# A selective scan whose products with C are added in pairs on the vector engine before the matrix engine sums them

**Profiler page.** The page is one execution under the profiler, slowest core; times in us unless marked ns, Lnnn a source line. Parts: engine busy times, 40 slices in busy tenths (PEclk is TensorE's granted clock), DMA queues, the critical chain, the costliest instruction groups (busy, mean ns, idle before and its releaser), DMA issues. The chain is left out here.

```text
span 2714.5 us, 32005 instructions
## 1 busy us (share of the span) xinstructions
PE 2218.4 (82%) x8079; PEld 1148.7 (42%) x8080; DVE 1450.7 (53%) x2391; ACT 1066.3 (39%) x3031; POOL 604.2 (22%) x630
## 2 busy tenths in 40 slices
PE   2877788989997999999888989997899817888870
PEld 0332244544443444444444544443555414444430
DVE  3499866767486476766756767486333310111116
ACT  1454235444373444445535444363433402222210
POOL 0144322323122132331222323122001040000006
PEclk8798899999898999998999999898999958999995
DMA  7344321333321223443221333320100057211127
GB/s 282 107 145 155 129 71 55 124 117 136 129 101 41 71 93 110 140 142 109 78 73 56 123 117 138 127 101 36 43 32 32 18 222 249 86 54 54 54 69 221
DMA packets 109714, 287.77 MB, mean 106 GB/s; under 512 B 14160, under 2 KB 15696, under 8 KB 107360
## 3 DMA queue, kind: packets, MB, share of 16 engines
q1 hardware_dynamic: 104416, 269.00, 28.4%
q0 software_dynamic: 5120, 16.78, 1.9%
HBM read 242.87 MB, written 42.88 MB: 105 GB/s over the span
## 5 line engine op out<-in xcount | busy, mean ns | idle before, releaser
L1438 POOL TENSOR_TENSOR hc<-st,bcr 128x512 f32<-128x512 f32 x256 | 360.8, 1409 | 1088.9 <-DVE st L1147 933.9
L1147 DVE TENSOR_TENSOR_SCAN st<-dA,dBu 128x512 f32<-128x512 f32 x256 | 342.8, 1339 | 31.7 <-ACT dA L836 1.3
L492 PE MATMUL ps<-hc,ident 128*128 128x512 f32 x512 | 293.7, 667 | 63.3 <-POOL hc L1438 38.9
L454 PE MATMUL ps<-wring,xT 128*128 128x512 f32 x768 | 344.1, 598 | 1.6 <-ACT xT L920 1.6
L454 PE MATMUL ps<-wring,attnT 128*128 128x512 f32 x640 | 280.9, 594 | 11.6 <-DVE attnT L1173 6.3
L1782 DVE TENSOR_TENSOR hmid<-gact,ps 128x352 f32<-128x352 f32 x39 | 20.3, 521 | 378.2 <-ACT gact L1710 319.4
L454 PEld LDWEIGHTS ps<-wring,xT 128*128 128x128 f32 x768 | 144.5, 191 | 181.9 <-issue 179.8
L674 PE MATMUL ps<-kv,qT 128*128 128x512 f32 (+3 forms) x512 | 186.2, 483 | 38.2 <-ACT prob L969 36.6
L836 ACT ACTIVATE dA<-dtv,a_neg 128x512 f32<-128x512 f32 x256 | 184.8, 726 | 64.5 <-DVE st L1147 64.5
L449 PE MATMUL ps<-ident,prob 128*128 128x128 f32 x1280 | 198.6, 284 | 13.8 <-ACT prob L969 7.1
L1142 DVE TENSOR_TENSOR dBu<-du,bcr 128x512 f32<-128x512 f32 x256 | 203.4, 794 | 8.5 <-DVE qrot L1272 2.3
(11 more groups left out here) (186 smaller groups left out, 3020.2 us busy)
## 6 DMA issues: line engine op xcount, KB each, us to landing
bcr<-bc_scratch SPq DMA_DIRECT2D x256, 512.0 KB, 3.6
wring<-in_qw SPq DMA_DIRECT2D x16, 1024.0 KB, 5.1
wring<-in_ow SPq DMA_DIRECT2D x16, 1024.0 KB, 6.2
wgu<-in_wgu SPq DMA_DIRECT2D x8, 1408.0 KB, 7.0
slot_scratch<-x SPq DMA_DIRECT2D x1, 9984.0 KB, 32.1
xin<-slot_scratch SPq DMA_DIRECT2D x39, 256.0 KB, 2.7
y_scratch<-yo SPq DMA_DIRECT2D x39, 256.0 KB, 2.0
wring<-in_kvw SPq DMA_DIRECT2D x8, 1024.0 KB, 8.5
```

The costliest lines, as they stand in the source:

```text
L454: last = mm(dst, lhs(k), rhs(k), start=(k == 0), stop=(k == n - 1))
L492: ya_ps.by(mm(ps[:, 7, :], ident[:], hc[:, i % RING, :], start=(n == 0), stop=(n == NS - 1)))
L1147: scan_ok.by(nc.vector.tensor_tensor_scan(st[:, i % RING, :], dA[:, i % AHEAD, :], dBu[:, i % 2, :], 0.0, ALU.mult, ALU.add))
L1438: hc_ok.by(tt(hc[:, i % RING, :], st[:, i % RING, :], bcr[:, i % RING, 1, :], ALU.mult))
```

**Starting point.**

- median of 3 runs: 2713.73 us (2709.68 to 2719.19)
- the profiled execution: 2716.32 us, span 2714.5 us
- TensorE (PE), whole span: 2218.4 us busy, 82%
- VectorE (DVE), whole span: 1450.7 us busy, 53%
- products with the identity (L492), two passes each: 512 passes, 293.7 us
- first attention of the first sequence, 106 to 322 us: PE 160.34 us, DVE 207.97 us of 216
- a second attention with slots, 454 to 692 us: PE 219.34 us, DVE 164.65 us of 238
- a later first attention, 726 to 845 us: PE 106.11 us, DVE 89.32 us of 119

**Computes.**

```python
def step(state, inp):
    d, b, c, u = inp
    dA = jnp.exp(d[..., None] * A)
    state = state * dA + (d * u)[..., None] * b[:, None, :]
    y = jnp.einsum('bdn,bn->bd', state, c)
    return (state, y)
_, ys = jax.lax.scan(step, state0, (dt_t, B_t, C_t, u_t))
y = jnp.moveaxis(ys, 0, 2)
y = y + D[None, :, None] * x
```

**Change tried.** VectorE gets a new operation, `pair(m)`: it waits for the products `hc` of steps 2m and 2m+1 and adds the first into the second. VectorE issues it in slot 2m+2, behind that slot's scan; the last one stands behind all slots. TensorE multiplies only the sum by the identity, in slot 2m+3. GpSimd's next use of a buffer waits for `pair` or for TensorE, as the buffer demands.

```diff
+PAIR = 2
-        ya_ps = signal("ya_ps", STEPS)
+        ya_ps = signal("ya_ps", STEPS // PAIR)
+        pair_ok = signal("pair_ok", STEPS // PAIR)
 # TensorE
-                def add(i):
-                    c, n = divmod(i, NS)
+                def add(m):
+                    c, n = divmod(PAIR * m, NS)
                     if n == 0:
                         if c:
                             wait1(y_fin, c)
                         else:
                             wait1(dtp_out, NC)
-                    wait1(hc_ok, i + 1)
-                    ya_ps.by(mm(ps[:, 7, :], ident[:], hc[:, i % RING, :], start=(n == 0), stop=(n == NS - 1)))
+                    wait1(pair_ok, m + 1)
+                    ya_ps.by(mm(ps[:, 7, :], ident[:], hc[:, (PAIR * m + 1) % RING, :], start=(n == 0), stop=(n == NS - PAIR)))
 
                 def slot(i):
                     if i is None:
                         return
-                    c, n = divmod(i, NS)
-                    if c == 0 or n < 2 or n > 3:
-                        if i >= 2:
-                            add(i - 2)
-                    elif n == 3:
-                        for k in range(2):
-                            add(NS * c + k)
+                    if i % PAIR and i >= 3:
+                        add((i - 3) // PAIR)
 
                 def end():
-                    add(STEPS - 2)
-                    add(STEPS - 1)
+                    add(STEPS // PAIR - 1)
 # VectorE
                 def finish(c):
-                    wait1(ya_ps, NS * (c + 1))
+                    wait1(ya_ps, NS // PAIR * (c + 1))
...
+                def pair(m):
+                    wait1(hc_ok, PAIR * (m + 1))
+                    even, odd = PAIR * m % RING, (PAIR * m + 1) % RING
+                    pair_ok.by(tt(hc[:, odd, :], hc[:, odd, :], hc[:, even, :], ALU.add))
...
                     scan_ok.by(nc.vector.tensor_tensor_scan(st[:, i % RING, :], dA[:, i % AHEAD, :], dBu[:, i % 2, :], 0.0,
                                                             ALU.mult, ALU.add))
+                    if i and i % PAIR == 0:
+                        pair(i // PAIR - 1)
...
+                pair(STEPS // PAIR - 1)
                 finish(NC - 1)
 # GpSimd
-                        wait1(ya_ps, i - RING + 1)
+                        wait1(ya_ps if (i - RING) % PAIR else pair_ok, (i - RING) // PAIR + 1)
```

More of the change, by code:

```diff
@@ L1157, in slot, with first_attention @@
                         finish(c - 1)
-                return taps, absolute, fold, inputs, finish, slot
-            def first_attention(wait, wait1, r, steps_of, slot, finish):
+                return taps, absolute, fold, inputs, pair, finish, slot
+            def first_attention(wait, wait1, r, steps_of, slot, pair, finish):
                 step = stepper(vs1, wait1)
@@ L1239, in second_attention @@
                 step = stepper(vs2, wait)
-                taps, absolute, fold, inputs, finish, slot = mixer(wait, wait1, r + 1)
+                taps, absolute, fold, inputs, pair, finish, slot = mixer(wait, wait1, r + 1)
                 def rotate(src, t, cos, sin):
@@ L1396, in _ @@
             wait, wait1 = waits(v, fixed(-1))
-            taps, absolute, fold, inputs, finish, slot = mixer(wait, wait1, 0)
+            taps, absolute, fold, inputs, pair, finish, slot = mixer(wait, wait1, 0)
             for c in range(NC):
@@ L1403, in _ @@
             inputs(0)
-            first_attention(wait, wait1, 0, lambda u: unit_steps(u, False), slot, finish)
+            first_attention(wait, wait1, 0, lambda u: unit_steps(u, False), slot, pair, finish)
             assert vs1.n == V_STEPS1 and vsm.n == V_STEPSM, (vs1.n, vsm.n)
@@ L1409, in _ @@
                 second_attention(wait, wait1, b, True)
-                taps, absolute, fold, inputs, finish, slot = mixer(wait, wait1, b + 1)
-                first_attention(wait, wait1, b + 1, lambda u: unit_steps(u, True), slot, finish)
+                taps, absolute, fold, inputs, pair, finish, slot = mixer(wait, wait1, b + 1)
+                first_attention(wait, wait1, b + 1, lambda u: unit_steps(u, True), slot, pair, finish)
             restart()
```

**Estimate beforehand.** It took VectorE to bound the first sequence's first attention and TensorE the second attentions, with waits for additions in gaps and heads. 26 + 28 + 17 − 17 = +54 us gave 2767; it predicted 2765 us, range 2725 to 2808.

**Effect.** Change in run time: +3.4%.

The changed kernel takes 2806.32 us (median; 2803.27 to 2812.79), the kernel before 2713.15: it is slower, with a ratio of 1.0344 and a 95% interval of [1.0318, 1.037].

The account below looks back on a forecast made before the run.

Parts of the forecast that it names:

- VectorE sets the end in the first attention of the first sequence: First sequence's first attention: VectorE, busy 207.97 of 216 us, gets 32 additions at 0.86 us, +26 us; saved products return nothing.
- TensorE waits in the gaps for an addition one slot ahead: Second attentions' gaps: TensorE waits 3.1 us twice in a gap, +4.5 net; over all gaps +28 us.
- The clock: Risk named without a size: longer idling could lower TensorE's granted clock and cost more.
- The last gap: Second attentions: the three last gaps, without rotations, save 1.7 us each.
- The heads: the step that failed: Second attentions' heads: TensorE's odd-slot product begins 0.9 us later, partly absorbed; 0.4 us on each of 42 heads, +17 us.
- Later first attentions give back 17 us: Later first attentions: TensorE busy 106.11 of 119 us; 30 products saved, of which two thirds count, −17 us.
- The case for faster: Gaps and heads: VectorE's additions come in time for TensorE, saving 48 us, 2666 us; chance of faster 0.09.

**Why the prediction was right in its direction and too small in its size.**

The forecast was 2765 us (2725 to 2808). Measured were 2806 us, just inside the range, with a loss of 93 us instead of 52. That it is inside owes something to luck: some 13 us were gained back where the change does nothing.

**The main cause.** The loss lies in the three second attentions that carry scan steps of the next sequence: 321.8, 321.9 and 321.9 us became 350.6, 350.3 and 346.6, in all +82; another 20 us lie in the first attention of the first sequence. In such a second attention 28 scan steps lie within heads, and 16 in four gaps between groups of heads, where TensorE makes projections between the steps. Kernels that take one step each split the 82. A gap is counted here from TensorE's first projection with a step behind it to its first product behind the gap's last step, and "heads" is all from there to the next gap.

| the three second attentions, us in all | | step | in the gaps | in the heads between gaps | ahead and behind |
|---|---|---|---|---|---|
| kernel before | 965.6 | | 221.9 | 488.7 | 255.0 |
| VectorE makes the additions, nobody uses them | 1002.9 | +37 | 238.4 | 512.3 | 252.2 |
| TensorE sums the pairs, one slot later than in the change | 976.9 | -26 | 187.4 | 532.9 | 256.6 |
| the change: TensorE sums a pair in the slot behind its addition | 1047.5 | +71 | 266.6 | 522.9 | 258.0 |

The largest step is the place of the sum, and it acts in the gaps: 266.6 us with the change, 187.4 one slot later. TensorE works in order; in the slot it came to the product before the addition had ended, and stood still for additions 27.7 us in one such stage, 14.7 of them in the gaps. With the same additions and the same products one slot later these waits were 2.8 us, and the whole kernel took 2747 us instead of 2806. (That run also reads a finished chunk a step later, so that TensorE's wait of 3.6 us for the bank in the second gap is gone too, about 11 of the 79 us in the three stages; and it holds 4 product buffers, which with smaller squares of ScalarE alone left the stage at 350.3 us.)

The heads are the second cause, and the place of the sum doesn't mend them: they are 34 us longer with the change, 24 with the additions alone, and 44 with the sum one slot later, where hardly a wait for an addition is left.

**VectorE sets the end in the first attention of the first sequence: right.** The prediction said 32 additions at 0.86 us, +26; the stage grew by 19.6 and VectorE's busy time by 20.9. The mis-sized term is the length of an addition, which took 0.67 us. VectorE's other instructions changed too, in this stage the product `dBu` from 860 to 1036 ns on average and the scan from 1518 to 1253. Before, 21 of the 64 scans ran beside a GpSimd product and took 2.12 us each, the others 1.22; with the change only 2 did. In the Trainium skill, "GPSIMD Engine Reference", the table of specifications says that GpSimd shares its SBUF interfaces with VectorE, with contention when a VectorE instruction has two SBUF inputs. The trace agrees for `dBu`, which has two: in this stage of the changed kernel it took at most 0.69 us with no GpSimd product beside it and up to 1.77 us beside one. The additions have two as well, ran beside a GpSimd product 30 times of 32, and took 0.67 us all the same.

**TensorE waits in the gaps for an addition one slot ahead: right, but too small.** The prediction said 3.1 us a wait; in the gap that it worked out, 2.85 was measured, twice. But this gap, said to grow by 4.5 us, grew by 5.9 (17.54 to 23.46), and all gaps of the three stages, said to cost 28 us, cost 45. The clock had been named as a risk and left without a price: TensorE's granted clock was 1.00 (2.4 GHz) in the projections ahead of the wait and 0.50 (1.2 GHz) in the product behind it, whose two passes took 1.87 us to the next start instead of 0.86, and over the whole stage the granted clock went from 0.97 to 0.93. This is why TensorE, with 21 products (18 us) less, was busy 293.4 us instead of 294.9. Products with zeros in place of the waits brought the clock back to 0.97 and the stage from 350.6 to 340.8 us, though they are additional work. The Trainium skill, "TensorE: Matmul & The Clock Gate", Part 1 on the clock gate, says that the throttled rate is the default and that activity releases it. The trace agrees: from the product's start to the next it took 1.87 us behind the wait and 0.96 behind the zeros. The last gap, said to save 1.7 us, saved nothing (17.3 and 17.6 us in the first stage).

**The heads: the step that failed.** The prediction worked out a delay of 0.9 us a head for TensorE's product, took more than half of it to be absorbed in waits for ScalarE, and put 0.4 us on each of 42 heads, 17 us. It priced TensorE's own wait alone. That wait was 13.0 us in the 14 heads of one stage, 0.9 a head, and the 36 heads between the gaps took 34 us longer, so on the whole nothing was absorbed. Nor is the wait all that counts: VectorE's additions alone, which no other engine waits for, made the three second attentions 37 us longer, 24 of them in the heads. VectorE is far from idle there. Here are 30 us of the heads behind the third gap, first in the kernel before, then with the change (windows; after the length the busy time of TensorE, its weight loads, VectorE, ScalarE and GpSimd):

```profile
648.00:678.00 30.00, 25.45 (x116) 15.58 (x115) 27.48 (x40) 20.75 (x49) 11.84 (x8) 1.00 0.45 159
```

```profile
690.00:720.00 30.00, 23.07 (x107) 14.30 (x108) 28.82 (x42) 20.48 (x49) 10.54 (x7) 1.00 0.45 156
```

VectorE was busy 27.48 us (the third after the length) and TensorE 25.45 before anything was added. The prediction had taken TensorE for the limit from an average of gaps and heads, 219 us of 238 against VectorE's 165, and that hid it.

**Later first attentions give back 17 us: wrong in size.** They gave 1.9 in all (109.7 to 109.0 us in the first). Of 11 products less in each (the prediction counted 10), 9.5 us, TensorE's busy time shows 4.7, as its granted clock fell from 0.94 to 0.89; and most of this didn't reach the end: in the first, TensorE's waits for the exponentials rose from 10.5 to 14.0 us, so these set the end there.

**The case for faster** (additions in time, 2666 us) had its chance in the run with the sum one slot later: there they were in time, the waits 2.8 us, and the kernel still took 1.0119 times as long as before. Even then VectorE's additions cost 24 us in the first attention of the first sequence, and the heads of the second attentions lose 44 us where the gaps give back 34.5.

Open: 26 us came back in the second attentions from 63 products, which at 0.86 us are 54. TensorE's idle time, 35.4 us in one stage with additions unused, was 40.8 with half the products and the sum late, so part of what is saved becomes waiting; how the rest divides between clock and chain isn't settled. Nor is it shown why the heads are longest with the late sum; that the shorter gaps leave more of VectorE's work to them is likely. The cause of the 13 us gained outside the stages that the change touches is open too.

**What to carry to other kernels.**

Moving work from a busier engine to an idler one pays only where the idler one isn't on the chain at that place: look at its busy share head by head, not over a stage, and try the moved work alone, with nobody using its result. An in-order engine needs the new input a slot ahead of its own place; taking it one slot later, with one more buffer, was worth 59 us here. It doesn't help where the engine that took over the work is itself full, as in these heads. A wait of TensorE is to be priced with the slower clock behind it.

**What was not expected of the hardware.**

Doing more on TensorE made the changed kernel faster: 52 records of products with zeros in one second attention, 22 us at 0.43 each, shortened it by 9.8 us; the granted clock rose from 0.93 to 0.97.
